# A gated cross-attention layer with an FP4 feed-forward on eight cores: six halves' attention values normalised by ScalarE, and one weight piece's rows in another buffer

## What was changed

YM of halves 0 to 5 is done by ScalarE, as four activations with one head's reciprocals as the scale, in place in PSUM, with a semaphore of their own. VectorE keeps YM of halves 6 to 15. The rows of the fourth piece (number 3) are loaded into h, the buffer of the feed-forward's hidden values, which is free then, so that load no longer waits for WS2, and that of piece 4 waits for WS2 instead of WS3; the first writes of h wait until WS3 has read the rows. All five step tables are ordered anew.

The diff; of the step tables only the part up to GU0 and just behind it is shown, and the rest of them is reordered in the same way:

```diff
--- before.py
+++ after.py
@@ -54,7 +54,10 @@
 
 SCALE_STEPS = 3
 
-W_BUFS, ROW_BUFS, W_SLOTS, WD_SLOTS, HT_SLOTS = 3, 1, 3, 4, 6
+
+AHEAD = 3
+
+W_BUFS, W_SLOTS, WD_SLOTS, HT_SLOTS = 3, 3, 4, 6
 
 
 PIECES = [(1, "up"), (1, "gate"), (0, "gate"), (0, "up"), (0, "down"), (1, "down"), (2, "up"), (2, "gate"),
@@ -190,6 +193,8 @@
 WIDE, EARLY_BANKS = 10, 5
 SP_BUFS, SPT_BUFS, Q_BUFS, QT_BUFS = 2, 2, 1, 1
 
+ACT_SCALES = 6
+
 
 def bank_of_half(n):
@@ the step tables, up to the first gate and up product, GU0 @@
 SYNC_STEPS
-XD0 KD0 XD1 XD2 V0 XD3 WD0 WD1 XD4 WA2 XD5 XD6 WD2 WB2 WA3 WE2 WD3 WB3 XD7 WE3 WA4 WD4 WA5 WB4 WE4 WA6 WD5 WB5 WD6
+XD0 KD0 XD1 V0 XD2 XD3 WD0 WD1 XD4 WA2 WD2 WA3 XD5 WB2 XD6 WE2 WD3 WB3 WE3 WA4 XD7 WD4 WA5 WB4 WD5 WE4 WB5 WA6 WE5
...
 VECTOR_STEPS
-LN0 LA0 B0 KC0 KC1 LN1 LA1 LN2 SM0 LA2 LN3 SM1 LA3 WS0 SM2 WI0 SM3 WS1 YR0 LN4 YM0 WI1 YA0 YR1 WQ0 YM1 SM4 YA1 SM5
-LA4 Z0 WS2 ZA0 YR2 WI2 YM2 LN5 YR3 SM6 YA2 YR4 YM3 LA5 WL0 WQ1 YA3 SM7 XS0 YM4 XI0 SM8 YA4 YR5 WS3 Z1 WI3 ZA1 WL1 XQ0
-YM5 LN6 YA5 LA6 YR6 WQ2 WL2 XS1 SM9 SM10 YM6 XI1 YA6 WL3 YR7 Z2 SM11 XQ1 YR8 YM7 YM8 YR9 YA7 ZA2 YA8 XL0 YR10 YM9 WS4
+LN0 LA0 B0 KC0 KC1 LN1 LA1 SM0 SM1 LN2 LA2 LN3 SM2 LA3 SM3 WS0 YR0 WI0 YR1 WS1 YA0 WI1 YA1 SM4 WQ0 SM5 YR2 Z0 LN4 YA2
+YR3 WS2 ZA0 WI2 LA4 SM6 WL0 WQ1 YA3 YR4 SM7 LN5 Z1 XS0 ZA1 LA5 XI0 YR5 WS3 YA4 YR6 SM8 WI3 WL1 LN6 YA5 LA6 SM9 YM6
+XQ0 XS1 WQ2 SM10 WL2 YA6 XI1 WL3 Z2 YR7 ZA2 YM7 SM11 YR8 XL0 YM8 YR9 YA7 YM9 YA8 XQ1 WS4 YR10 YA9 YM10 WQ3 YA10 WI4
...
 GPSIMD_STEPS
-LP0 LP1 LP2 LP3 WU0 WG0 WU1 XP0 LP4 LP5 WG1 XU0 WU2 XP1 XG0 LP6 WG2 XU1 WU3 XG1 XP2 WF2 WG3 XU2 WF3 XP3 XG2 XP4 LP7
+LP0 LP1 LP2 LP3 WU0 WG0 WU1 XP0 LP4 WG1 XP1 LP5 XU0 WU2 LP6 XG0 WG2 XU1 XP2 WU3 XG1 WF2 WG3 XU2 WF3 XP3 XG2 LP7 XP4
...
 SCALAR_STEPS
-Q0 TH0 QC0 VC0 Q1 EX0 QC1 EX1 PC0 Q2 PC1 EX2 Q3 QC2 WR0 PC2 EX3 QC3 EX4 PC3 EX5 PC4 WH0 WR1 PC5 XN0 Q4 EX6 QC4 EX7
-PC6 Q5 WH1 PC7 XR0 EX8 QC5 WR2 PC8 WH2 XN1 WH3 Q6 EX9 EX10 PC9 XR1 PC10 XH0 EX11 WC2 PC11 WR3 XN2 QC6 XH1 WC3 XR2
+TH0 Q0 QC0 VC0 Q1 EX0 QC1 EX1 PC0 Q2 EX2 PC1 EX3 PC2 YM0 YM1 QC2 Q3 WR0 PC3 EX4 QC3 YM2 EX5 PC4 YM3 WH0 PC5 WR1 EX6
+XN0 Q4 PC6 EX7 QC4 WH1 YM4 YM5 PC7 Q5 EX8 XN1 XR0 QC5 WR2 PC8 WH2 EX9 WH3 EX10 PC9 Q6 XH0 EX11 PC10 XR1 WC2 PC11 WR3
...
 TENSOR_STEPS
-W18 KT0 W5 QT0 GT0 W2 SC0 SC1 QT1 PT0 SC2 SC3 PT1 PV0 QT2 PV1 QT3 PT2 SC4 SC5 PV2 PT3 SC6 PT4 WT0 PV3 PT5 PV4 W1 PV5
-SC7 QT4 PT6 SC8 PT7 WT1 SC9 PV6 QT5 PV7 W1 PT8 WT2 W1 WT3 PV8 SC10 W8 PT9 SC11 PT10 XT0 PV9 PV10 PT11 W2 XT1 QT6 PV11
-GU0 SC12 GU1 PT12 SC13 GU2 XT2 PV12 PT13 GU3 QT7 PV13 XT3 GU4 SC14 HT0 SC15 GU5 PT14 GU6 PT15 XT4 PV14 PV15 GU7 HT1
+W14 KT0 GT0 W3 QT0 W2 SC0 W2 SC1 QT1 W1 PT0 SC2 SC3 PT1 PV0 PT2 PV1 QT2 PT3 PV2 SC4 SC5 QT3 PV3 PT4 SC6 WT0 W1 PT5
+SC7 PV4 PV5 PT6 W4 QT4 WT1 PV6 PT7 SC8 W1 SC9 PV7 QT5 PT8 W2 WT2 SC10 WT3 PV8 PT9 SC11 XT0 PT10 PV9 W2 PT11 QT6 PV10
+W2 PV11 XT1 GU0 SC12 GU1 PT12 SC13 GU2 XT2 PV12 PT13 GU3 QT7 PV13 XT3 SC14 GU4 SC15 HT0 PT14 GU5 PT15 GU6 PV14 XT4
...
@@ -325,7 +329,7 @@
         x_code = codes[:, code_size(1024) + code_size(512):]
 
 
-        w_rows = sb("w_rows", [P, ROW_BUFS, 1024])
+        w_rows = sb("w_rows", [P, 1, 1024])
         w_scales = sb("w_scales", [P, 2, top_size(64) + 64 + TOP_ROW])
         w_spread = sb("w_spread", [P, 2, 2 * D_MODEL])
         spread = nc.dram_tensor("spread", (len(PIECES), 2 * 16 * 1024), F32, kind="Internal").ap()
@@ -380,7 +384,7 @@
 
         ln1_stats, ln1_aggr, ln1_rstd = sem("ln1_stats"), sem("ln1_aggr"), sem("ln1_rstd")
         q_made, qT_made, logits_ps, maxima_made = sem("q_made"), sem("qT_made"), sem("logits_ps"), sem("maxima_made")
-        exp_made, rs_made, att_scaled = sem("exp_made"), sem("rs_made"), sem("att_scaled")
+        exp_made, rs_made, att_scaled, early_scaled = sem("exp_made"), sem("rs_made"), sem("att_scaled"), sem("early_scaled")
         pT_made, pv_ps, x1_made = sem("pT_made"), sem("pv_ps"), sem("x1_made")
         ln2_stats, ln2_aggr, ln2_rstd = sem("ln2_stats"), sem("ln2_aggr"), sem("ln2_rstd")
         xn_made = sem("xn_made")
@@ -389,7 +393,7 @@
         x_round, x_quant = sem("x_round"), sem("x_quant")
         xT_hi_made, xT_lo_made = sem("xT_hi_made"), sem("xT_lo_made")
         w_loaded = [sem(f"w_loaded{n}") for n in range(W_BUFS)]
-        rows_loaded = [sem(f"rows_loaded{n}") for n in range(ROW_BUFS)]
+        rows_loaded, ahead_loaded = sem("rows_loaded"), sem("ahead_loaded")
         scales_stored = [sem(f"scales_stored{n}") for n in range(2)]
         scales_spread = [sem(f"scales_spread{n}") for n in range(2)]
         w_tops, w_scale, w_units, w_codes = sem("w_tops"), sem("w_scale"), sem("w_units"), sem("w_codes")
@@ -436,6 +440,10 @@
 
             return [slice(0, D // 2), slice(D // 2, D)] if n == 0 else [slice(0, D)]
 
+        def half_scaled(n):
+
+            return (early_scaled, HALF * (n + 1)) if n < ACT_SCALES else (att_scaled, n + 1 - ACT_SCALES)
+
         def turn_bank(turn):
             return tr[turn % 2][:, 0, :]
 
@@ -448,6 +456,10 @@
                 return tanh_made, 1
             return {"QT": qT_made, "PT": pT_made, "XT": xT_lo_made, "HT": hT_lo_made, "WT": wT_lo_made}[name], n + 1
 
+        def rows_before(i):
+
+            return [j for j in range(TURNED, i) if j != AHEAD]
+
         def w_piece(i):
 
             n = piece_size(i)
@@ -456,7 +468,8 @@
         def w_row_scales(i):
 
             n = piece_size(i)
-            return w_rows[:, spread_before(i) % ROW_BUFS, 0:n], w_scales[:, i % 2, 0:top_size(64)], w_scales[:, i % 2, top_size(64):]
+            rows = h[:].rearrange("p b n -> p (b n)") if i == AHEAD else w_rows[:, 0, :]
+            return rows[:, 0:n], w_scales[:, i % 2, 0:top_size(64)], w_scales[:, i % 2, top_size(64):]
 
         def w_factors(i, which):
 
@@ -528,7 +541,7 @@
             def load_rows(i):
                 buf = w_row_scales(i)[0]
                 sync.dma_start(buf, w_by_rows[:, PIECE_START[i]:PIECE_START[i + 1]]
-                               ).then_inc(rows_loaded[spread_before(i) % ROW_BUFS], 16)
+                               ).then_inc(ahead_loaded if i == AHEAD else rows_loaded, 16)
 
             def load_weights(i):
                 sync.dma_start(w_piece(i)[0], w_by_chunks[:, PIECE_START[i]:PIECE_START[i + 1]]
@@ -550,8 +563,11 @@
                 if stage == "V":
                     sync.dma_start(v_in, ctx_kv[:, D:2 * D]).then_inc(v_loaded, 16)
                 if stage == "WA":
-                    if n >= TURNED + ROW_BUFS:
-                        sync.wait_ge(w_tops, n - ROW_BUFS + 1)
+                    if n == AHEAD:
+                        sync.wait_ge(v_scaled, 1)
+                        sync.wait_ge(bias_made, 5)
+                    elif rows_before(n):
+                        sync.wait_ge(w_tops, rows_before(n)[-1] + 1)
                     load_rows(n)
                 if stage == "WD":
                     if n - W_BUFS >= TURNED:
@@ -734,6 +750,12 @@
                     values = v[:].rearrange("p j (h d) -> p (j h) d", d=DH + 1)[:, :, 0:DH]
                     act.activation(values, v_in.rearrange("p (h d) -> p h d", d=DH), ACT.Copy,
                                    scale=tanhs[0:KEYS, 0:1]).then_inc(v_scaled, 1)
+                elif stage == "YM":
+                    m, values = n % 4, of_values(logits_bank(n)[:, 0:HALF_COLS + HALF])
+                    act.wait_ge(rs_made, n + 1)
+                    for hd in range(HALF):
+                        act.activation(values[:, hd, 0:DH], values[:, hd, 0:DH], ACT.Copy,
+                                       scale=rs[:, HALF * m + hd:HALF * m + hd + 1]).then_inc(early_scaled, 1)
                 elif stage == "PC":
                     if n >= SPT_BUFS:
                         act.wait_ge(pv_ps, n - SPT_BUFS + 1)
@@ -772,6 +794,8 @@
                     if b >= 2:
 
                         act.wait_ge(turn_filled, TURN["HT", unit_of(b - 2, 1)] + 1)
+                    else:
+                        act.wait_ge(w_tops, AHEAD + 1)
                     act.wait_ge(gu_ps, n + 1)
                     act.activation(h_tile(b, i), gu[n % 3][:, 0, 0:w],
                                    ACT.Silu).then_inc(silu_made, 1)
@@ -854,7 +878,7 @@
                     m = n % 4
                     dve.wait_ge(pv_ps, n + 1)
                     if n >= 4:
-                        dve.wait_ge(att_scaled, n - 3)
+                        dve.wait_ge(*half_scaled(n - 4))
                     dve.reciprocal(rs[:, HALF * m:HALF * (m + 1)], of_values(logits_bank(n)[:, 0:HALF_COLS + HALF])[:, :, DH]
                                    ).then_inc(rs_made, 1)
                 elif stage == "YM":
@@ -866,7 +890,7 @@
                 elif stage == "YA":
                     t, j = divmod(n, 2)
                     half = x1[:, t, HALF_COLS * j:HALF_COLS * (j + 1)].rearrange("p (h d) -> p h d", d=DH)
-                    dve.wait_ge(att_scaled, n + 1)
+                    dve.wait_ge(*half_scaled(n))
```

(60 more changed lines are left out.)

## What the kernel has to compute

```python
def fp4_quant_dequant(x):      # blocks of 16 along the last dimension
    scale = max(max|x| of the block / 6.0, 1e-12)
    return nearest of +-[0, .5, 1, 1.5, 2, 3, 4, 6] to x / scale, times scale
def fp4_linear(x, w):
    return einsum('bsk,nk->bsn', fp4_quant_dequant(x), fp4_quant_dequant(w))
# x (4, 2048, 512), context (4, 77, 1024): K and V; 8 heads of 64; hidden size 1408
q = layernorm(x)
x = x + tanh(g_xattn) * (softmax(q K^T / 8 + b + mask) V)
n = layernorm(x)
x = x + tanh(g_ffn) * fp4_linear(silu(fp4_linear(n, w_gate)) * fp4_linear(n, w_up), w_down)
```

## Where the time went without the edit

| | us |
|---|---|
| median of 3 runs | 256.69 (256.26 to 258.59) |
| the profiled execution's own time | 258.07 |
| its span on the slowest core, core 7 | 256.3, mean granted clock 0.985 |
| its span on core 1 | 255.2, clock 0.993 |
| its span on the other six | 251.8 to 252.7, clock 1.000 |

### Its profile

One profiled execution on the slowest core, in us unless ns is written; L12 is line 12 of the kernel. 1 busy time (PEld: TensorE's weight loads), 2 busy tenths in 40 slices (PEclk: granted clock), 3 DMA queues, 4 the chain that ended last, 5 costly groups with the idle time before them and its releaser, 6 DMA issues.

```text
span 256.3 us, 4305 instructions; the slowest of 8 cores (251.8 to 256.3 us)
## 1 busy us (share of the span) xinstructions
PE 247.8 (97%) x1324; PEld 210.5 (82%) x1324; DVE 176.0 (69%) x479; ACT 130.7 (51%) x270; POOL 190.0 (74%) x185
## 2 busy tenths in 40 slices
PE   7899988999999999999999999999999999999994
PEld 5599877888888888888888888888888989878973
DVE  3799999589898988866685726675644654453563
ACT  2899998579988163622553335436142423111230
POOL 7448897959999999989899999998489471511140
PEclk9999998599999999999999999999999999999999
DMA  6960535355523455182156372304231000011123
GB/s 137 322 207 13 152 116 196 92 99 169 156 82 88 138 157 190 23 281 82 54 152 177 108 207 83 107 9 123 72 104 63 0 0 3 0 41 42 43 83 123
DMA packets 14295, 27.50 MB, mean 107 GB/s; under 512 B 5670, under 2 KB 5926, under 8 KB 14272
## 3 DMA queue, kind: packets, MB, share of 16 engines
q1 hardware_dynamic: 14264, 27.22, 35.8%
q10 hardware_dynamic: 8, 0.00, 0.0%
HBM read 24.17 MB, written 3.05 MB: 106 GB/s over the span
## 4 chain that ended last, share of the span: by engine, by line
PE 82%; DMA 6%; DVE 4%; POOL 4%; issue 1%; ACT 1%; SPq 1%; DVEq 0%; POOLq 0%
PE gu L1068 16%; PE gu L1070 16%; PE gu L1069 16%; PE tr L978 7%; PE down L1092 7%; PE down L1094 7%; PE down L1093 7%; DMA h<-ctx_kv 3%; PE att L1041 2%; DMA w_spread<-spread 2%; DMA spread<-w_scales 2%; POOL w_in L603 1%; PE att L1028 1%; POOL w_in L648 1%; PE gu L1028 1%
## 5 line engine op out<-in xcount | busy, mean ns | idle before, releaser
L1068 PE MATMUL gu<-wgu_hi,xT_hi 128*128 128x512 f32 (+1 forms) x192 | 74.3, 387 | 0.0
L1070 PE MATMUL gu<-wgu_hi,xT_lo 128*128 128x512 f32 (+1 forms) x192 | 72.1, 376 | 0.0
L1069 PE MATMUL gu<-wgu_lo,xT_hi 128*128 128x512 f32 (+1 forms) x192 | 72.0, 375 | 0.0
L432 DVE TENSOR_SCALAR codes<-codes 128x544 uint16<-128x544 uint16 (+3 forms) x53 | 25.4, 480 | 27.0 <-ACT codes L677 26.9
L776 ACT ACTIVATE h<-gu 128x256 f32<-128x256 f32 (+1 forms) x48 | 17.2, 364 | 51.0 <-PE gu L1070 40.0
L1070 PEld LDWEIGHTS gu<-wgu_hi,xT_lo 128*128 128x128 f32 x192 | 36.6, 190 | 6.7
L1068 PEld LDWEIGHTS gu<-wgu_hi,xT_hi 128*128 128x128 f32 x192 | 36.8, 191 | 6.0
L1069 PEld LDWEIGHTS gu<-wgu_lo,xT_hi 128*128 128x128 f32 x192 | 36.6, 191 | 5.9
L603 POOL TENSOR_TENSOR h<-codes,scales 128x512 f32<-128x512 f16 (+2 forms) x27 | 23.9, 887 | 20.8 <-DVE codes L432 19.4
L603 POOL TENSOR_TENSOR h<-h,scales 128x512 f32<-128x512 f32 (+2 forms) x27 | 24.3, 901 | 17.5 <-DVE scales L807 17.4
L656 POOL TENSOR_TENSOR w_in<-codes,w_spread 128x1024 f32<-128x1024 f16 (+1 forms) x16 | 35.2, 2201 | 2.6 <-DVE codes L432 2.4
(11 more groups left out here) (108 smaller groups left out, 473.9 us busy)
## 6 DMA issues: line engine op xcount, KB each, us to landing
w_in<-w_by_chunks SPq DMA_DIRECT2D x15, 512.0 KB, 4.8
w_rows<-w_by_rows SPq DMA_DIRECT2D x13, 512.0 KB, 4.0
w_spread<-spread SPq DMA_DIRECT2D x6, 512.0 KB, 5.0
x<-x SPq DMA_DIRECT2D x8, 256.0 KB, 6.4
w_spread<-spread SPq DMA_DIRECT2D x8, 256.0 KB, 3.3
...
```

The lines of the kernel that those rows point to most:

```text
L432: engine.tensor_scalar(run_of(bits, m, CODE_ROW), gapped_code(bits, m), ROUNDER, ROUNDER, ALU.add, ALU.subtract).then_inc(done, 1)
L1068: pe.matmul(dst, xT_hi[:, t, k, :], hi, start=(k == 0), stop=False)
L1069: pe.matmul(dst, xT_hi[:, t, k, :], lo, start=False, stop=False)
L1070: last = pe.matmul(dst, xT_lo[:, t, k, :], hi, start=False, stop=(k == KD - 1))
```

## Forecast, written ahead of the run

The prediction took ScalarE and VectorE to bound the kernel up to the first gate and up product, and TensorE from there. It added that product's 2.3 us shift to 256.7 us for 259.0 us, range 255.0 to 262.0.

## Measured

Change in run time: +1.5%.

After the change the kernel takes 260.37 us (median of 4 runs, 260.07 to 260.97); before it took 257.64 us in the runs beside it (256.26 to 259.17). The ratio is 1.0152, with an interval of 1.0096 to 1.0207, so the kernel became slower by a little over 1% and not clearly by 2%. The forecast was 259.0 us with a range of 255.0 to 262.0.

The account below looks back on a forecast made before the run.

Parts of the forecast that it names:

- the weight factors' chain: Ahead of the first gate and up product: may end 1 to 2 us earlier, but ScalarE hides it.
- 24 per-head activations add 4.7 us: On ScalarE ahead of that product: four 64-column copies take about 0.78 us, so six multiplications add 4.7 us.
- the earlier tanh and the idle spots: On ScalarE ahead of its last copy before that product: they give back some 0.8 us of the added work.
- the first gate and up product would move by 2.3 us: Start of that product: from an estimated 45.1 to 47.8 us, 2.7 later, taken as a 2.3 us shift.
- an estimated 45.1 us: Old start of that product without the factors' delay: 43.5 us plus 1.6 for transposes and last products with V.
- The last products with V and the transposes in front of it: Between ScalarE's last copy, ending at 46.8 us, and that product: about 1.0 us at full clock.
- a better overlap: Shift of that product: the new order overlaps better, so 2.3 us is taken, a little less than 2.7.
- the slowest core's loss of clock would stay: Slowest core, clock 0.50 from 45 to 50 us, span 256.3 against 252 on most: the drop was expected to stay.
- The sum: Whole kernel: 256.7 + 2.3 = 259.0 us, with the slowest core's clock drop kept.
- my own theory: Experiments: ScalarE's work sets that product's start; multiplications back on VectorE in the new order bring it 2.5 to 4.5 us earlier.

## Looking back

### Why the total was right and some of its steps were not

The main cause of the measured loss is that after the change neither ScalarE nor VectorE is done in the old time with its work ahead of the first gate and up product: ScalarE because of the six multiplications, VectorE because of the new order of its steps. ScalarE is the later of the two and sets that product. On an undisturbed core the product came 4.83 us later (49.29 instead of 44.46), with the rest of the kernel at 208.2 us both times, so all of the loss lies ahead of it. From 18 to 44 us ScalarE was busy for 25.4 of 26 us before and for all 26.0 after; four activations of 64 columns cost 0.78 us from start to start, so the six halves added 4.7 us. The proof that ScalarE sets the product after the change is the kernel with one 256-column activation for a half: it cut 2.6 us of ScalarE's work and moved the product 2.57 us earlier.

VectorE is close behind. With the multiplications back on it, in the new order, the kernel still took 260.07 us and the median core 257.1 us instead of 257.6, and VectorE was busy for 25.80 of the 26 us. The shares are best counted from the second exponential, which leaves out how early a core starts: from there to the product it was 32.44 us before, 35.21 in the new order with the old first steps and VectorE multiplying, and 35.88 with ScalarE multiplying. So 2.8 us belong to the new order alone and 0.7 us to the move on top of it, and 1.4 us lie ahead of the second exponential.

The second cause is the new start. With ScalarE's and TensorE's first steps put back alone, the first gate and up product came 1.83 us earlier, at 47.46, and all of that is there at the second exponential (11.58 instead of 13.42 us). The other 3.0 us are the 4.7 of ScalarE less what it made up: its idle time between the first exponential and its last copy ahead of the product fell from 0.69 to 0.03 us, and its first exponential started 0.4 us earlier than before (10.26 against 10.70). Some 0.6 us of the difference the rows do not assign.

Point by point:

- That ScalarE, and no longer the weight factors' chain, would decide when the first gate and up product starts: right. After, the chain runs from ScalarE's copy of the transposed exponentials at 46.63 us over the last products with V and the transposes to that product (core 7).
- That 24 per-head activations add 4.7 us, worked out from the 77-column exponentials: right, 4.7 measured from start to start. ScalarE's busy time between the second exponential and its last copy ahead of the product rose by less, from 29.7 to 33.6 us. The Trainium skill, "ScalarE: Activation LUTs", section "Rules for kernel authors", says to budget about 0.3 us for an ACTIVATE plus 0.83 ns for each element; by it four of 64 columns would take an estimated 1.4 us. The traces agree on the second figure and not on the first: 0.195 us from start to start at 64 columns and 0.35 at 256 make 0.8 ns for a column and 0.14 us for the instruction. For work in a row the measured distance from start to start decides.
- That the earlier tanh and the idle spots would give back 0.8 us: this step failed, with the wrong sign. The new start costs 1.83 us. On all eight cores the four products of the first logits took 1.12 to 1.23 us instead of the 0.69 that they took on seven cores before, and on all eight with the old start. The granted clock read 0.57 to 0.63 from 8 to 12 us on five of the cores and 1.00 on the other three, which had the slow products all the same. The tanh in front makes ScalarE wait for the gates' few bytes, to 5.8 to 7.7 us by core; on the core where it came at 5.8 us nothing waited, and the product was still 1.89 us later than with the old start. On the slowest core, where it came at 7.7, it added 1.0 us to that. The idle spots closed only with the old start.
- That the first gate and up product would move by 2.3 us: mis-sized, 4.83 on core 2. The base was reckoned from the slowest core, at an estimated 45.1 us, on which a late transfer held that product back; on the undisturbed cores it stood at 44.0 to 44.6. The last products with V and the transposes in front of it were put at 1.0 us and took 1.6 (47.39 to 49.01 us on core 7), and ScalarE's last copy ended at 47.3 us there instead of 46.8. And 2.7 was rounded down to 2.3 for a better overlap, which no run shows: the new order alone costs 2.8 us. A shift must be counted from the cores where nothing else waits.
- That the slowest core's loss of clock would stay: wrong, and it makes up for a part of the step above. Before, core 7's factors landed late, GpSimd's multiplication waited 1.6 us for them, TensorE stood still for 1.1 us at 42.4 us, and its granted clock went to 0.50 (1.2 GHz) from 45 to 50 us; the core ended 4.3 us behind the six undisturbed ones. After, on all eight cores this multiplication starts at 35.1 to 36.6 us, no such wait is left, and the clock there is 1.00 (2.4 GHz). The slowest core stood 1.9 us above the median core in 19 executions of before (medians 254.3 and 252.4) and 0.95 above it in 4 of after (258.55 and 257.6).
- The sum: the forecast had +2.3 and no change at the slowest core. Measured on typical cores it was +5.2 us (252.4 to 257.6), less 0.95 that the slowest core regained. The base was 0.6 us too high as well: 256.7 us, where the median of those 19 executions is 256.12. The shift was 2.9 us too small; the other two errors took back 1.55 of it, which leaves the 1.4 us between 259.0 and 260.37. That it came out so close is luck. With the right shift and the other two terms as they were the forecast would have been 261.9, just inside the range.

What did not hold of my own theory: to undo the move is not to undo the loss. In the new order VectorE had 1.6 us less work done from 8 to 18 us than before, and was full from there on (25.79 of 26 us, with the multiplications on it and the old first steps); its table puts two maxima, whose logits come late, ahead of the row statistics. That these two places are the reason is read from the tables and the timeline, and no run moved them alone; the 1.6 us are not the whole 2.8 either. The move in the old order, on the other hand, made the product 9.4 us later and the kernel 267.2 us, since each multiplication waits in ScalarE's queue for a reciprocal and holds up the exponentials behind it. Order and move depend on each other, and neither share can be read without the other. The rows' other buffer alone, in the old order, gave a ratio of 0.9996 (0.9917 to 1.0075), and an undisturbed core's product was no later with it (44.11 and 44.46 us).

The Trainium skill, "Trainium Kernel Development and Optimization", section "Performance Expectations", calls the busy time of matmuls a bad metric, since they are pipelined. These traces agree: before, core 2's TensorE read 25.08 of 26 us busy from 18 to 44 us, and only 3.9 us of the chain of work in that stretch are TensorE's.

Open: which of the new first steps made the first logits' products slow on every core, what makes up the rest of the new order's 2.8 us, and which of its steps keep the late transfer off the chain. The other buffer alone doesn't.
